# First layer's selective scan on eight cores: ScalarE's preparation steps placed on other states, last states copied four at a time, D*x added by a TensorE matmul, one closing product on VectorE

**Profile.** How to read it: one execution, slowest core, us unless ns; L and a number is a source line. 1 busy time by engine, 2 the same in 40 slices (tenths; PEclk the granted TensorE clock), 3 DMA queues, 4 the chain that set the end, 5 groups by cost and what they waited for, 6 DMA issues and landing times. The chain is left out here.

```text
span 6979.4 us, 80063 instructions; the slowest of 8 cores (6875.4 to 6979.4 us)
## 1 busy us (share of the span) xinstructions
PE 4819.3 (69%) x22842; PEld 2090.1 (30%) x23227; DVE 3545.5 (51%) x4348; ACT 3149.4 (45%) x4478; POOL 2137.9 (31%) x1768
## 2 busy tenths in 40 slices
PE   4866656565566358585589969999974966666655
PEld 2322323232232124242332224444432422222222
DVE  4657778878788325125443300000024667767754
ACT  3546656556555127011136521211111358888893
POOL 0017778777787120114001111111120021111112
PEclk9976678687686679797689869998876977777777
DMA  4340011101100500766201169998654100000005
GB/s 105 78 76 17 14 27 37 32 24 39 27 30 27 143 1 13 140 149 201 84 18 28 24 120 169 167 167 155 120 166 115 31 2 18 15 13 15 13 12 167
DMA packets 162000, 488.26 MB, mean 70 GB/s; under 512 B 37694, under 2 KB 62910, under 8 KB 141352
## 3 DMA queue, kind: packets, MB, share of 16 engines
q0 software_dynamic: 45392, 257.91, 21.0%
q1 hardware_dynamic: 116184, 225.21, 10.6%
HBM read 591.27 MB, written 105.33 MB: 100 GB/s over the span
## 5 line engine op out<-in xcount | busy, mean ns | idle before, releaser
L653 POOL TENSOR_TENSOR l0shc<-l0shh,l0sC 128x512 bf16<-128x512 bf16 x1024 | 1222.2, 1200 | 414.2 <-DVE l0shh L871 351.8
L871 DVE TENSOR_TENSOR_SCAN l0shh<-l0sdA,l0shst,l0su 128x512 bf16<-128x512 f32 x768 | 940.8, 1265 | 270.1 <-ACT l0shst L791 158.8
L696 PE MATMUL l0su<-l0sB,l0sdt 128*128 128x128 bf16 x4096 | 506.3, 262 | 669.2 <-DVE l0shh L871 653.4
L2559 DVE TENSOR_SCALAR l3bd<-l3bS,l3bk 128x1024 f32<-128x1024 f32 x512 | 638.0, 1278 | 319.4 <-ACT l3be L2508 276.0
L809 ACT ACTIVATE l0sdA<-l0sde,a_A 128x512 f32<-128x512 f32 x1024 | 718.1, 710 | 14.0 <-DVE l0shh L871 13.8
L696 PEld LDWEIGHTS l0su<-l0sB,l0sdt 128*128 128x128 bf16 x4096 | 331.8, 115 | 1078.3 <-issue 1061.9
L2482 PE MATMUL l3bC<-l3be,a_V 128*65 128x512 bf16 x1024 | 395.0, 477 | 292.8 <-ACT l3be L2508 207.0
L2508 ACT ACTIVATE l3be<-l3bd 128x2048 bf16<-128x2048 f32 x256 | 473.8, 1902 | 147.6 <-PE l3bC L2482 147.0
L2090 DVE TENSOR_SCALAR l2xou<-l2xo,a_gat 128x512 f32<-128x512 f32 x64 | 45.1, 746 | 962.4 <-PE l2xo L2053 962.4
L2067 ACT ACTIVATE l2xhT<-l2xh 128x512 bf16<-128x512 f32 x256 | 152.9, 597 | 820.6 <-PE l2xh L2039 820.6
L2039 PE MATMUL l2xh<-l2xT,l2xw 128*128 128x512 bf16 x2007 | 476.6, 400 | 36.7 <-DMA l2xw<-l_w 33.7
(11 more groups left out here) (417 smaller groups left out, 7528.8 us busy)
## 6 DMA issues: line engine op xcount, KB each, us to landing
l2xw<-l_w POOLq DMA_DIRECT2D x64, 1024.0 KB, 26.2
l2xv<-l_w POOLq DMA_DIRECT2D x64, 1024.0 KB, 18.6
l0swz<-l_wzb SPq DMA_DIRECT2D x64, 256.0 KB, 3.2
l1xw<-l_we POOLq DMA_DIRECT2D x8, 2048.0 KB, 16.6
l_eo<-l1xob SPq DMA_DIRECT2D x48, 256.0 KB
l0lnx<-x SPq DMA_DIRECT2D x16, 512.0 KB, 3.7
l_xc<-l0fxc SPq DMA_DIRECT2D x16, 512.0 KB, 2.7
l0sxr<-l_xc SPq DMA_DIRECT2D x64, 128.0 KB, 2.8
```

Of the source, the lines that this page charges most:

```text
L653: e.tensor_tensor(out=cR[n % 4][:], in0=hR[n % 6][:], in1=Ct[s][:], op=ALU.mult) \
L696: i = e.matmul(pU[n % 3][:, rows(t4)], dxT[m % 2][:, t4, :], DG[s][:, t4, :], start=True, stop=True)
L871: e.tensor_tensor_scan(out=hR[n % 6][:], data0=dA[n % 4][:], data1=pU[n % 3][:], initial=hst[:, c, s:s + 1] if k4 else 0.0, op0=ALU.mult, ...
L2559: e.tensor_scalar(out=d[q % NR][:, (n % 2) * 1024:(n % 2) * 1024 + 1024], in0=pS[n % 2][:], scalar1=k2[h % 4][:, jt:jt + 1], scalar2=1e-12 ...
```

**Timings so far.**

| | us |
|---|---|
| time, median of three (lowest, highest) | 7001.82 (6914.15, 7081.46) |
| time of the profiled execution | 6980.98 |
| span of the slowest core (core 4) | 6979.4 |
| scan phase, first to last scan, 471.1 to 2276.6 | 1806 |
| VectorE busy in it (all its groups) | 1454 |
| GpSimd busy in it: 1222.2 products, 79.8 dt, 72.8 dt*x, 30.4 residual | 1405 |
| ScalarE busy in it | 1222 |
| TensorE matmul busy in 600 to 900, of 300.00 | 183.26 |
| granted TensorE clock in 600 to 900; in 900 to 1200 | 0.67; 0.80 |

**Reference program.**

```python
xz = x @ W_in
xi, z = split(xz)
xc = silu(causal_conv(xi) + conv_b)
dt_r, Bp, Cp = split(xc @ W_x)
dt = softplus(dt_r @ W_dt + b_dt)
A = -exp(A_log)                       # (d_inner, 16)
def step(h, inp):
    x_i, dt_i, B_i, C_i = inp
    h = exp(dt_i[..., None] * A) * h + dt_i[..., None] * B_i[:, None, :] * x_i[..., None]
    return (h, einsum('bds,bs->bd', h, C_i))
y = scan(step)                        # over the tokens
y = (y + xc * D) * silu(z)
s = y @ W_out                         # then x = x + s * g
```

**Patch.**

- ScalarE's eight preparation steps stand behind the decays of states 0, 2, 3, 6, 8, 10, 13 and 14, where they stood behind 0 to 7; the evacuation of the transposed dt*x moves from state 10 to 11, GpSimd's dt and dt*x from states 4 and 5 to 5 and 6.
- The scan results stand in one tile of eight slots, where there were six tiles; one activation copies the last columns of four states, at every fourth state.
- `close` is gone: sixteen diagonal matrices of D are built once by VectorE, and one 128x512 matmul a chunk adds D*x into `pY` ahead of the sixteen sums.
- `gate` reads `pY` in PSUM and the bf16 gate, where it read the f32 tile `t1` in SBUF; it stands at state 6. `silu_z` moves from state 12 of the chunk before to state 2 of its own chunk. The exponent buffer of z goes from two tiles to one.

```diff
--- before.py
+++ after.py
@@ -539,15 +539,15 @@
         yb = p.sbs("yb", 2, [128, 16, TC], BF16)
         brow = yb[1][0:DS, 0:4, :].rearrange("p a b -> p (a b)")
         wo = p.sb("wo", [128, 16, D], BF16)
-        ea, dt, ez = p.sbs("ea", 2, [128, TC], F32), p.sbs("de", 2, [128, TC], F32), p.sbs("ez", 2, [128, TC], F32)
+        ea, dt, Z = p.sbs("ea", 2, [128, TC], F32), p.sbs("de", 2, [128, TC], F32), p.sb("ez", [128, TC], F32)
         dx, zc, sg = p.sbs("dx", 2, [128, TC], BF16), p.sbs("zc", 2, [128, TC], BF16), p.sbs("sg", 2, [128, TC], BF16)
-        hR, cR = p.sbs("hh", 6, [128, TC], BF16), p.sbs("hc", 4, [128, TC], BF16)
-        t1 = p.sbs("t1", 2, [128, TC], F32)
+        hR, cR = p.sb("hh", [128, 8, TC], BF16), p.sbs("hc", 4, [128, TC], BF16)
+        dD = p.sb("dD", [128, 16, 128], BF16)
         xr, gr, f1 = p.sbs("fx", 2, [128, D], F32), p.sbs("fg", 2, [128, D], BF16), p.sbs("f1", 2, [128, 512], F32)
         bL, cL, xcL, wzL, xrL, grL, stored = p.hw(), p.hws(DS), p.hws(3), p.hws(2), p.hws(2), p.hws(2), p.hws(2)
         wdtL, woL = p.sw(), p.sws(2)
         (dec, umm, scan, hc, ysum, carry, dtmm, zmm, relu, zcopy, prep, dtsum, dxm, xturn, xtev, bturn, btev, diag,
-         gated, closed, yg, omm, fgate, fadd) = p.sems(24)
+         diagD, gated, yg, omm, fgate, fadd) = p.sems(24)
 
         def out_piece(m):
 
@@ -566,7 +566,7 @@
 
                 def load_xc(m):
                     k4, c = divmod(m, 16)
-                    closed.wait_ge(e, m - 2)
+                    ysum.wait_ge(e, 16 * (m - 3) + 1)
                     e.dma_start(out=xcr[m % 3][:], in_=xc_d[c * 128:(c + 1) * 128, k4 * TC:(k4 + 1) * TC]) \
                         .then_inc(*xcL[m % 3].up())
 
@@ -650,11 +650,11 @@
                         scan.wait_ge(e, n + 1)
                         cL[s].wait_ge(e, k4 + 1)
                         ysum.wait_ge(e, n - 3)
-                        e.tensor_tensor(out=cR[n % 4][:], in0=hR[n % 6][:], in1=Ct[s][:], op=ALU.mult) \
+                        e.tensor_tensor(out=cR[n % 4][:], in0=hR[:, n % 8, :], in1=Ct[s][:], op=ALU.mult) \
                             .then_inc(*hc.up())
-                        if s == 4 and m + 1 < NM:
+                        if s == 5 and m + 1 < NM:
                             make_dt(m + 1)
-                        if s == 5 and m + 1 < NM:
+                        if s == 6 and m + 1 < NM:
                             make_dx(m + 1)
                     if out_piece(m) is not None:
                         add_x(out_piece(m))
@@ -698,10 +698,14 @@
 
                 def sum_states(n):
                     m, s = divmod(n, 16)
+                    if s == 0:
+                        yg.wait_ge(e, m - 1)
+                        diagD.wait_ge(e, 1)
+                        xcL[m % 3].wait_ge(e, m // 3 + 1)
+                        e.matmul(pY[m % 2][:], dD[:, m % 16, :], xcr[m % 3][:], start=True, stop=False)
                     hc.wait_ge(e, n + 1)
-                    if s == 0:
-                        closed.wait_ge(e, m - 1)
-                    e.matmul(pY[m % 2][:], ident, cR[n % 4][:], start=s == 0, stop=s == 15).then_inc(*ysum.up())
+                    i = e.matmul(pY[m % 2][:], ident, cR[n % 4][:], start=False, stop=s == 15)
+                    i.then_inc(*ysum.up())
 
                 def out_mm(j, part):
 
@@ -755,7 +759,7 @@
 
                     c = m % 16
                     bdt = cols[:, c, 5:6]
-                    E, Dt, Z = ea[m % 2], dt[m % 2], ez[m % 2]
+                    E, Dt = ea[m % 2], dt[m % 2]
                     dtmm.wait_ge(e, m + 1)
                     dtsum.wait_ge(e, m - 1)
                     e.activation(out=E[:], in_=pM[0][:], func=AF.Abs, bias=bdt, scale=1.0)
@@ -771,6 +775,7 @@
                     e.activation(out=E[:], in_=E[:], func=AF.Ln, bias=1.0, scale=1.0).then_inc(*prep.up())
                     yield
                     zmm.wait_ge(e, m + 1)
+                    prep.wait_ge(e, 5 * m)
                     e.activation(out=Z[:], in_=pM[1][:], func=AF.Exp, bias=0.0, scale=-1.0).then_inc(*prep.up())
                     yield
                     gated.wait_ge(e, m - 1)
@@ -785,11 +790,12 @@
                     e.activation(out=sg[m % 2][:], in_=Z[:], func=AF.Exp, bias=0.0, scale=-1.0).then_inc(*prep.up())
                     yield
 
-                def carry_out(n):
-                    m, s = divmod(n, 16)
-                    scan.wait_ge(e, n + 1)
-                    e.activation(out=hst[:, m % 16, s:s + 1], in_=hR[n % 6][:, TC - 1:TC], func=AF.Copy, bias=0.0,
-                                 scale=1.0).then_inc(*carry.up())
+                def carry_out(q):
+
+                    m, s = divmod(4 * q, 16)
+                    scan.wait_ge(e, 4 * q + 4)
+                    e.activation(out=hst[:, m % 16, s:s + 4], in_=hR[:, 4 * (q % 2):4 * (q % 2) + 4, TC - 1], func=AF.Copy,
+                                 bias=0.0, scale=1.0).then_inc(*carry.up())
 
                 def turned(m):
                     xturn.wait_ge(e, m + 1)
@@ -808,11 +814,11 @@
                         scan.wait_ge(e, n - 3)
                         e.activation(out=dA[n % 4][:], in_=dt[m % 2][:], func=AF.Exp, bias=0.0,
                                      scale=Acol[:, m % 16, s:s + 1]).then_inc(*dec.up())
-                        if 2 <= n < 770:
-                            carry_out(n - 2)
-                        if s < 8:
+                        if n % 4 == 1 and 4 < n < 773:
+                            carry_out(n // 4 - 1)
+                        if s in (0, 2, 3, 6, 8, 10, 13, 14):
                             next(steps, None)
-                        if s == 10 and m + 1 < NM:
+                        if s == 11 and m + 1 < NM:
                             turned(m + 1)
 
             @b.vector
@@ -824,18 +830,12 @@
                                     in1=bcol[:, 4 * k4:4 * k4 + 4, s:s + 1].to_broadcast([128, 4, 128]), op=ALU.mult) \
                         .then_inc(*diag.up())
 
-                def close(m):
-                    ysum.wait_ge(e, 16 * m + 16)
-                    yg.wait_ge(e, m - 1)
-                    e.scalar_tensor_tensor(out=t1[m % 2][:], in0=xcr[m % 3][:], scalar=cols[:, m % 16, 6:7],
-                                           in1=pY[m % 2][:], op0=ALU.mult, op1=ALU.add).then_inc(*closed.up())
-
                 def gate(m):
                     k4, c = divmod(m, 16)
-                    closed.wait_ge(e, m + 1)
+                    ysum.wait_ge(e, 16 * m + 16)
                     gated.wait_ge(e, m + 1)
                     omm.wait_ge(e, 8 * (k4 - 1))
-                    e.tensor_tensor(out=yb[k4 % 2][:, c, :], in0=t1[m % 2][:], in1=sg[m % 2][:], op=ALU.mult) \
+                    e.tensor_tensor(out=yb[k4 % 2][:, c, :], in0=pY[m % 2][:], in1=sg[m % 2][:], op=ALU.mult) \
                         .then_inc(*yg.up())
 
                 def silu_z(m):
@@ -851,6 +851,9 @@
                     e.scalar_tensor_tensor(out=f1[j % 2][:], in0=pO[:], scalar=0.5, in1=gr[tt % 2][:, cols512(j % 2)],
                                            op0=ALU.mult, op1=ALU.mult).then_inc(*fgate.up())
 
+                for c in range(16):
+                    i = e.tensor_scalar(out=dD[:, c, :], in0=ident, scalar1=cols[:, c, 6:7], scalar2=None, op0=ALU.mult)
+                i.then_inc(*diagD.up())
                 bturn.wait_ge(e, 1)
                 e.tensor_copy(out=bcol[:].rearrange("p a b -> p (a b)"), in_=pO[:].bitcast(BF16)[:, 0:256]) \
                     .then_inc(*btev.up())
@@ -864,26 +867,23 @@
                         n = m * 16 + s
                         dec.wait_ge(e, n + 1)
                         umm.wait_ge(e, n + 1)
-                        hc.wait_ge(e, n - 5)
-                        carry.wait_ge(e, min(n - 5, 768))
+                        hc.wait_ge(e, n - 7)
+                        carry.wait_ge(e, min(n // 4 - 1, 192))
                         if k4:
-                            carry.wait_ge(e, n - 255)
-                        e.tensor_tensor_scan(out=hR[n % 6][:], data0=dA[n % 4][:], data1=pU[n % 3][:],
+                            carry.wait_ge(e, (n - 256) // 4 + 1)
+                        e.tensor_tensor_scan(out=hR[:, n % 8, :], data0=dA[n % 4][:], data1=pU[n % 3][:],
                                              initial=hst[:, c, s:s + 1] if k4 else 0.0, op0=ALU.mult, op1=ALU.add) \
                             .then_inc(*scan.up())
                         if c == 15 and k4 < 3 and s >= 1:
                             diagonal(k4 + 1, s - 1)
                         if c == 0 and k4 and s == 0:
                             diagonal(k4, 15)
-                        if m and s == 5:
-                            close(m - 1)
-                        if m and s == 7:
+                        if m and s == 2:
+                            silu_z(m)
+                        if m and s == 6:
                             gate(m - 1)
```

(3 more changed lines are left out.)

**Effect.** The kernel now needs 5.2% less time.

The changed kernel takes 0.9477 of the time of the kernel before, 95% interval [0.9369, 0.9585]: 5.2% faster, or about 366 us of 7001.82 (291 to 442). The lowest of its executions took 6585.51 us, the lowest of before 6914.15, which is 329 us more.

What follows compares the result with a forecast made beforehand. It took VectorE's scans, held back by ScalarE's waits, to bound the scan phase; 166 us of idle time plus 80 us of closing work less 10 us gave 235 us off, so 6767 us, range 6685 to 6880 us.

Steps and rivals of the forecast that it cites:

- VectorE's scans are the spine: Scan phase, 1806 us: VectorE's groups are busy 1454 us, scans idle 391 us, nearly all put down to ScalarE.
- the waits for the closing product (`gate`) and for the z projection would go: ScalarE's steps moved to states 14 and 8: waits of 218.6 and 146.0 us should go.
- the one for the dt projection stay: ScalarE's dt step stays behind state 0 and keeps its 182.8 us wait; 100 us of VectorE idle time left to it.
- new couplings to GpSimd and TensorE: Scan phase: 125 us of idle time kept for nearly full GpSimd and slow TensorE; 166 us of idle time go.
- the closing work is 80 us less: VectorE's path: removing `close` saves 45.5 us, `gate` going from 1267 to 722 ns saves 34 us; together 80 us.
- GpSimd's products would stretch beside a busier VectorE: Scan phase: GpSimd's products lengthen beside a busier VectorE, taking 10 us off the gain, leaving 235 us.
- the fewer copies are worth nothing: Last-state copies on ScalarE: fewer of them lie on an engine with room; no gain was counted.
- The rival: TensorE's in-order queue: D*x matmul and lower clock stall each chunk 5 us, 320 us, about 7090 us; slower chance 0.03.

**Why the prediction was wrong: right way, size too small.**

The main cause of the gain is the placement of ScalarE's preparation steps, with the side steps that moved along with them (silu(z), dt, dt*x and the evacuation of the transposed dt*x). Put alone into the kernel before, it shortens the scan phase (from the start of the first scan to that of the last, median of the eight cores) from 1800.7 to 1525.9 us; the whole change reaches 1474.6 us. The phase explains 326 us of the measured 5.2% (366 us, 291 to 442). The program behind the phase is the same, took 4615 and 4701 us on two cores of one execution before, and gives no ground for the other 40 us; between the lowest executions of the two kernels lie 329 us, as much as the phase gives.

- **That VectorE's scans are the spine and ScalarE's waits hold them back: right.** With the placement alone the scans' idle time fell from 391 to 142.8 us; with the whole change it is 146.5 us. The forecast's 1454 us of VectorE work counted overlaps of neighbouring instructions twice (with the 391 us of idle time it comes to more than the phase); counted once it is 1418 us.
- **That the waits for the closing product (`gate`) and for the z projection would go, and the one for the dt projection stay: right.** They went from 218.6 to nothing and from 146.0 to 4.5 us; the third is 225.9 us. Of the scans' idle time, 109.3 us stand ahead of state 1, behind the dt step, as before (109.5). The forecast had set 100 us aside for it.
- **That another 125 us of idle time would be left, by new couplings to GpSimd and TensorE: wrong, and this is the step that failed.** The forecast reasoned that GpSimd, busy 1405 us, would become nearly as full as VectorE, and that TensorE is slow where its clock is low. GpSimd did become full, 1347.68 us of 1477 against VectorE's 1328.68, yet on the slowest core the scans never wait for it (16.9 us before; at most 4.1 us on any other core after), and they wait 35.6 us for TensorE (37.7 before). So the idle time fell by 244.5 us, not by 166. Ahead of the scans of states 5 and 8, behind the z step and the last gate step, the kernel before stood idle for 115.9 and 101.9 us; 3.0 us and nothing are left. The eight slots for scan results are not what keeps GpSimd from holding the scans back: with the placement alone and the six old tiles the scans wait 3.9 us for it, and in the changed kernel with ScalarE's steps and the closing product on their old states, eight slots and all, 50.2 us.
- **That the closing work is 80 us less: right.** `close` took 45.5 us, and the closing product fell from 79.8 to 41.6 us. Put back on VectorE, the two instructions made the phase 57 us longer.
- **That GpSimd's products would stretch beside a busier VectorE, 10 us: wrong in sign.** The products fell from 1222.2 to 1177.5 us, and the scans from 940.8 + 300.8 to 919.7 + 293.0 us, 29 us that the sum lacked. Silu(z) took 14 of them back, from 36.9 to 50.8 us.
- **That the fewer copies are worth nothing: right where tried.** With single copies in the changed kernel the phase is 1469.5 us, as long as with copies of four. In a kernel whose steps stand on the old states it was not tried.
- **The rival, that the D*x matmul ahead of a chunk's first sum and a lower clock would stall TensorE: it did not happen.** The granted clock in the phase rose, from 0.73 to 0.82, and the scans waited for TensorE for 35.6 us, where it was 37.7.

In one sum: forecast 166 (idle) + 80 (closing) - 10 = 235 us; measured 241 us less idle time and 89 us less VectorE work, 330 us on the slowest cores. The missing 95 us are 75 of idle time that was held back for couplings that did not come, and about 20 us of work that became shorter where it was thought to become longer. The range went wrong with it: its lower end of 6685 us allowed at most 317 us.

The gains do not add up from both ends. The placement is worth 275 us in the kernel before, but the old states of ScalarE's eight steps cost only 99 us in the kernel after. The largest part of the reason is that two parts of the change cut one loop: ScalarE's last gate step waited for a product that VectorE made after its scan of state 7, and the decay of state 8 stood behind it. Moving the step cuts the loop; so, in part, does making the product one state earlier. In the kernel before, the scans of state 8 stood idle for 101.9 us; with only the product moved from state 7 to 6 for 27.5 us. In the changed kernel with ScalarE's steps on their old states the same two figures are 102.2 and 27.5 us. Of the 176 us between 275 and 99, 74 are this. Some 21 us more belong, ahead of state 11, to the evacuation, which moved along in the one run and stayed moved in the other, 20 us are VectorE work that got shorter with the placement in the kernel before only, and most of the rest stands ahead of states 1 and 5. With the product at state 6 ScalarE waited for it for 146.9 us in the kernel before, with its two closing instructions, and for 74.4 in the changed kernel, with one; the idle time ahead of state 8 is 27.5 us in both. The phase fell by 89 us in the changed kernel (1662.2 to 1573.3) as the product moved, and by only 38 us in the kernel before (1800.7 to 1762.4), where 32 us more came up ahead of state 5, behind the z step; why is open.

The Trainium skill, page "Perfetto Trace Analysis", section "Optimization Strategy", advises to find the gaps of the engine for which one optimizes, to determine what blocks it there, and to make those dependencies start sooner or complete faster. The traces agree: VectorE is the engine that is busiest in the phase (1418 of 1807 us), its gaps named ScalarE, ScalarE's waits named the three steps, and moving steps without removing any work gave 275 of 326 us.

**What to carry to other kernels.**

When engines with in-order queues serve a loop, place a step that waits for another engine several iterations behind its producer, where the buffers allow it, before you take any work away: here the same instructions on other states gave 275 us, and in the kernel so placed four times fewer copies gave nothing. When you price such a move, sum the idle time of the busiest engine by the step of the loop that it stands ahead of: here 115.9 and 101.9 us behind the two steps that moved far, all but 3.0 us of which went, and 109.5 us behind the one that stayed, which stayed. Hold back for the other engines what the trace before shows for them (here 37.7 us on TensorE and 16.9 on GpSimd), not a reserve for how full they look (here 125 us). Do not price by the helping engine's wait itself: in two kernels with the closing product on the same state ScalarE waited 146.9 and 74.4 us for it, and the idle time behind that step was 27.5 us in both. And price a part of a change both ways, added to the old and taken from the new: two parts that cut the same loop look large on one side and small on the other.

**What the runs showed of the hardware.**

A 128x512 VectorE product with both inputs in SBUF is not a fixed price beside a busy GpSimd. The closing product, minimum, median and longest, with the f32 tile in SBUF (placement alone, core 4), and then with PSUM as its first input (kernel after, core 1):

```profile
L838 DVE TENSOR_TENSOR l0syb<-l0st,l0ssg x64: 665/1322/1634, 527.4 to 2010.4; 128x512 bf16<-128x512 f32 x64
```

```profile
L838 DVE TENSOR_TENSOR l0syb<-l0sy,l0ssg x64: 655/659/692, 564.5 to 1983.8; 128x512 bf16<-128x512 f32 x64
L843 DVE TENSOR_TENSOR l0ssg<-l0ssg,l0szc x64: 548/611/2594, 501.6 to 1963.1; 128x512 bf16<-128x512 bf16 x64
```

The shortest is nearly the same, 665 and 655 ns; the median is 1322 against 659 ns. It is the operand and not the state that decides: in the changed kernel with D*x and the f32 tile back on VectorE the product at state 6 took 1406 ns in the mean, and with PSUM as its input at state 7 it took 667. Silu(z), still with two SBUF inputs, had a median of 611 ns and ran up to 2594. The prediction priced the new product by `close` (722 ns), which was near the 660 ns measured, but not for the reason one would think, the width of the data: both forms have an f32 and a bf16 input. The Trainium skill, page "SBUF — State Buffer", section "Who interferes with whom", says that a VectorE instruction with two SBUF inputs contends with a GpSimd instruction that reads SBUF, and one with at most one SBUF input, outside the 2-port performance modes, does not. The closing product agrees, with a longest of 692 ns in the second form and a median of 1322 in the first; silu(z) agrees by its longest only, as most of its instructions were short beside GpSimd's products too.

The granted clock of TensorE was higher where the scans went faster: 0.73 in the phase before, 0.83 with the placement alone, 0.82 after, while TensorE's idle time before the input matmuls fell from 668 to 384 and 280 us and a summing matmul went from 498 to 440 and 444 ns. Such a figure is a mean over time at 2.4 and at 1.2 GHz; it was 1.00 between 1020 and 1040 us of the trace before. The pace is not all that the clock follows: in the kernel before with only the closing product moved the idle time was 584 us, less than the 668 before, and the clock was 0.69, lower than before; and in one execution of the changed kernel with steps and product on their old states it was 0.72 on core 4 and 0.80 on core 7. There the phases were 1669.1 and 1662.6 us, so that 0.08 of clock went with 7 us. How much of the 275 us is owed to faster matmuls in the chains that ScalarE waits for was not separated; an estimate from that one pair of cores makes it a small part. The Trainium skill, page "Perfetto Trace Analysis", section "Matmul Optimizations", says that the matmul engine scales its power with its use, so that matmuls should run back to back in batches. The traces before, with the placement alone and after agree in their direction; the one with only the closing product moved does not.
